# Token-mixing products as row tiles, the values' products moved into the attention steps, and a reciprocal split in two parts

**Trace summary.** How to read it: one execution, slowest core, us unless ns; L and a number is a source line. 1 busy time by engine, 2 the same in 40 slices (tenths; PEclk the granted TensorE clock), 3 DMA queues, 4 the chain that set the end, 5 groups by cost and what they waited for, 6 DMA issues and landing times.

```text
span 760.1 us, 9895 instructions
## 1 busy us (share of the span) xinstructions
PE 660.9 (87%) x3944; PEld 422.4 (56%) x3944; DVE 486.3 (64%) x649; ACT 313.7 (41%) x459; POOL 216.0 (28%) x247
## 2 busy tenths in 40 slices
PE   4898897688977999999889999798977889799986
PEld 2344445466745666666547774344455567667754
DVE  3528879965676776767515356359699765766752
ACT  2231231233416775657544543220421335486651
POOL 1133845331002231221023243216744220121100
PEclk9899998889979999999979999999989799999999
DMA  9600000000010000000000013000000000000000
GB/s 340 273 1 0 1 0 1 1 1 1 1 63 2 2 3 3 2 1 2 2 1 1 1 56 125 1 0 1 0 1 0 1 1 1 0 4 3 16 17 28
DMA packets 4693, 18.18 MB, mean 24 GB/s; under 512 B 1188, under 2 KB 2726, under 8 KB 3496
## 3 DMA queue, kind: packets, MB, share of 16 engines
q1 hardware_dynamic: 4648, 17.55, 6.2%
HBM read 16.24 MB, written 1.05 MB: 23 GB/s over the span
## 4 chain that ended last, share of the span: by engine, by line
PE 62%; DVE 28%; ACT 5%; issue 3%; DMA 1%; SPq 0%; POOL 0%; DVEq 0%
PE PS L613 6%; PE PS L468 5%; PE PS L844 5%; PE PS L469 5%; DVE mx L1275 4%; DVE PS L1081 4%; PE PS L858 4%; PE PS L800 3%; PE PS L825 3%; PE PS L530 3%; PE PS L724 2%; PE PS L715 2%; PE PS L877 2%; PE PS L734 2%; DVE xm L1051 2%
## 5 line engine op out<-in xcount | busy, mean ns | idle before, releaser
L1275 DVE TENSOR_REDUCE mx<-PS 128x2 f32<-128x1024 f32 (+1 forms) x96 | 117.2, 1221 | 49.1 <-PE PS L800 35.5
L1565 ACT ACTIVATE probs<-PS 128x1024 f32<-128x1024 f32 x96 | 98.0, 1021 | 59.8 <-PE PS L825 59.6
L1777 POOL CAST mxs<-mx 128x8 fp32r<-128x8 f32 x32 | 6.1, 191 | 202.9 <-DVE mx L1275 202.9
L844 PE MATMUL PS<-probs,vp 128*32 128x256 f32 x768 | 52.9, 395 | 0.0
L587 PE MATMUL PS<-vhi,sel 128*128 128x512 f32 x64 | 38.6, 602 | 16.5 <-DVE xc L1096 4.9
L1707 POOL TENSOR_TENSOR xm<-xm,xaP 128x1024 f32<-128x1024 f32 x20 | 44.3, 2229 | 23.7 <-DVE xm L1051 23.7
L825 PE MATMUL PS<-qst,kst 64*128 64x256 f32 x384 | 41.0, 291 | 9.9 <-ACT probs L1565 8.8
L1081 DVE TENSOR_TENSOR PS<-PS,kS 128x512 f32<-128x512 f32 x64 | 43.6, 687 | 9.4 <-PE PS L590 9.3
L825 PEld LDWEIGHTS PS<-qst,kst 64*128 64x128 f32 x384 | 33.9, 189 | 17.7 <-ACT probs L1565 12.7
L1715 POOL TENSOR_TENSOR sq<-sq,rr 128x512 f32<-128x512 f32 x16 | 20.4, 1277 | 81.1 <-DVE sq L1096 81.1
L468 PE MATMUL PS<-xm,wr 128*128 128x512 f32 x72 | 38.7, 620 | 5.3 <-DVE xm L1051 4.4
(11 more groups left out here) (215 smaller groups left out, 1523.9 us busy)
## 6 DMA issues: line engine op xcount, KB each, us to landing
wa<-in_wa SPq DMA_DIRECT2D x1, 3328.0 KB, 23.9
wr<-in_w SPq DMA_DIRECT2D x3, 1024.0 KB, 5.0
xm<-in_sel SPq DMA_DIRECT2D x1, 1536.0 KB, 10.5
wr<-in_w SPq DMA_DIRECT2D x1, 1280.0 KB, 13.2
wa<-in_wa SPq DMA_DIRECT2D x1, 1280.0 KB, 7.3
wr<-in_w SPq DMA_DIRECT2D x1, 1152.0 KB, 5.2
X<-in_x SPq DMA_DIRECT2D x2, 512.0 KB, 5.4
C<-in_ctx SPq DMA_DIRECT2D x1, 1024.0 KB, 16.8
```

The costliest lines, as they stand in the source:

```text
L844: last = mm(PS[32 * h:32 * h + 32, 4, (G % 2) * SEQ:(G % 2 + 1) * SEQ], vp[:, place, block + kt, head * VW:head * VW + 32], probs[:, G % 2 ...
L1275: v.tensor_reduce(out, got, AX_X, ALU.max).then_inc(s.max_ready, 1)
L1565: a(probs[:, G % 2, kk, t].rearrange("p e i q -> p e (i q)"), PS[:, 0:2, :], ACT.Exp)\
```

**Old kernel.**

- time, median of 3 runs: 762.39 us (759.33 to 762.67)
- profiled execution, its own time: 762.05 us
- its span: 760.1 us
- granted TensorE clock, mean: 0.953
- PE busy: 660.9 us (87%), 3944 instructions
- PEld (weight load) busy: 422.4 us (56%)
- DVE (VectorE) busy: 486.3 us (64%)
- ACT (ScalarE) busy: 313.7 us (41%)
- POOL (GpSimd) busy: 216.0 us (28%)
- chain that ended last, by engine: PE 62%, DVE 28%, ACT 5%, issue 3%

**Computes.**

```python
# blocks 0 and 2 (b=4, l=256, e=256, h=32 heads of s_=8)
xa = _ln(x, ln1_w, ln1_b)
sx = jnp.concatenate([state[:, 1:2] - xa[:, :1], xa[:, :-1] - xa[:, 1:]], axis=1)
xxx = jnp.tanh((xa + sx * maa_x) @ maa_w1).reshape(b, l, 5, 32)     # e -> 5 x 32
xxx = jnp.einsum('blfd,fde->blfe', xxx, maa_w2)                     # 32 -> e, five times
xm = xa[:, :, None] + sx[:, :, None] * (maa_stack + xxx)
xk, xw, xv, xr, xg = (xm[:, :, j] for j in range(5))
w = jnp.exp(-jnp.exp(time_decay + jnp.tanh(xw @ td_w1) @ td_w2))    # e -> 64 -> e
r, k, v, g = xr @ Wr.T, xk @ Wk.T, xv @ Wv.T, silu(xg @ Wg.T)
# per head: out = r (u * k v + s);  s = k v + w s  along the 256 tokens
x1 = x + group_norm(out) * g @ Wo.T
xc = _ln(x1); x = x1 + sigmoid(xr2 @ Wfr.T) * (square(relu(xk2 @ Wfk.T)) @ Wfv.T)
# blocks 1 and 3 (16 heads of 16)
q, k, v = latents @ q_w, h @ k_w, h @ v_w
attn = softmax(where(mask, q k / scale, -inf))
x = (attn @ v) @ out_w + ...
```

**Change tried.** For half 0 the second `maa1` product (the fifth mixing input, 32 rows) is made as four 32-column tiles of 128 tokens each, and the products with maa_w2 take only the 32 rows that are not zero: eight of 512 tokens from different row groups, and for the fifth input eight of 128 tokens from four row groups. Half 1 keeps the full-width form. The first pair of these is now issued before `maa1` of half 1. The decay's two upward products take 64 rows each, with the weights held twice. The values' projections of all batches move into the attention steps, in both attentions (`early_v` is gone). The reciprocal of the softmax denominators is split into a high and a low fp32r part by two new VectorE operations, and each float32 product that spreads it becomes two fp32r products. Two `begin` turns fewer stand between the last finish stages.

```diff
 CSIZES = dict(mean=P, eps=1, y_eps=1, token_pick=BLOCKS * P, head_mean=P, head_sum=P, reduce=2 * 32, ident=P,
-              head_pick=CH * P, any_pick=P, blocks=BLOCKS, sum_pick=GROUPS * P, head_var=CH * 32, sums=32, key_aug=1, query_aug=1)
-RSIZES = dict(spread=S * P, k_high=4 * P, k_low=4 * P, q_high=4 * P, q_low=4 * P)
+              head_pick=CH * P, any_pick=P, blocks=BLOCKS, head_var=CH * 32, sums=32, key_aug=1, query_aug=1)
+RSIZES = dict(spread=S * P, k_high=4 * P, k_low=4 * P, q_high=4 * P, q_low=4 * P, sum_pick=GROUPS * P)
 A1_VECS = dict(q_b=CH, k_b=CH, o_b=CH, norm=CH, b1=MT, b2=CH, v_b=DIM)
...
 PE_END = (["last"] + ["first"] + ["last"] + ["first"] + ["last"] + ["begin"] + ["last"] * 7 + ["begin"] * 2 +
-    ["last"] * 2 + ["begin"] + ["last"] * 2 + ["begin"] + ["last"] * 4)
-DVE_END = (["last"] * 2 + ["first"] * 2 + ["last"] * 11 + ["begin"] + ["last"] * 3 + ["begin"] + ["last"] * 2)
+    ["last"] * 8)
+DVE_END = (["last"] * 2 + ["first"] * 2 + ["last"] * 15 + ["begin"] + ["last"])
 ACT_END = (["first"] * 12 + ["last"] * 4 + ["begin"] * 2 + ["last"] * 4 + ["begin"] + ["last"] * 4)
...
+        MIXED = (CH * (MIX - 1) + 1, CH * MIX)
+        def mixed(ly, hf, j, c):
+            base = sum(MIXED) * ly + (MIXED[0] if hf == 1 else 0)
+            if hf == 1:
+                return base + CH * j + c + 1
+            return base + (2 * CH * (j // 2) + 2 * c + j % 2 if j < MIX - 1 else CH * (MIX - 1)) + 1
         def tok(t):
...
                         (2, 2): (more, [("k", b + 1, 0, 1)]), (2, 3): (more, [("q", b + 1, 0)]),
-                        (3, 0): (late, [("v", b, 0, 0)]), (3, 1): (late, [("v", b, 0, 1)]),
-                        (3, 2): (late, [("v", b, 1, 0)]), (3, 3): (late, [("v", b, 1, 1)])}
+                        (3, 0): (inside, [("v", b, 0, 0)]), (3, 1): (inside, [("v", b, 0, 1)]),
+                        (3, 2): (inside, [("v", b, 1, 0)]), (3, 3): (inside, [("v", b, 1, 1)])}
                 return rows[g, i][1] if rows[g, i][0] else []
             if i == 0:
                 return []
-            rows = {0: [(old >= 0, ("sum", old)), (own, ("q", b, 1))],
+            rows = {0: [(old >= 0, ("sum", old)), (inside, ("v", b, 0, 0)), (inside, ("v", b, 0, 1)), (own, ("q", b, 1))],
                     1: [(old >= 0, ("den", old, 0)), (old >= 0, ("den", old, 1)), (more, ("k", b + 1, 0, 0))],
...
             first = [("q", 0, 0), ("q", 0, 1), ("k", 0, 0), ("k", 0, 1)]
-            first += [("v", b, i) for b in early_v(at) for i in range(keys(at) // SEQ)]
             uses, ends = list(first), list(first)
...
                 pe.wait_ge(s.xin_ready, CH * (st + 1))
-                for m in range(2):
+                for m in range(1 + hf):
                     last = over_channels(B + 2 + m, lambda kt: W("maa1", kt, m * P), lambda kt: xc[:, CH * hf + kt])
+                if hf == 0:
+                    for q in range(BLOCKS):
+                        for kt in range(CH):
+                            last = mm(PS[32 * q:32 * q + 32, B + 3, 0:P], W("maa1", kt, P, LORA),
+                                      xc[:, kt, q * P:(q + 1) * P], start=kt == 0, stop=kt == CH - 1,
+                                      skip_group_check=True)
                 last.then_inc(s.maa1_ready, 1)
+            def mixes_in_tiles(ly):
+                st = HALVES * ly
+                for pair in range(2):
+                    for c in range(CH):
+                        for j in (2 * pair, 2 * pair + 1):
+                            i, rows = CH * j + c, slice(LORA * j, LORA * (j + 1))
+                            if i >= 4:
+                                pe.wait_ge(s.dx_ready, MIX * CH * st + i - 3)
+                            mm(PS[:, i % 4, :], wr[rows, WOFF["maa2"] + j * DIM + c * P:][:, 0:P],
+                               sq[rows, 0], start=True, stop=True).then_inc(s.mix_ready, 1)
+                    yield
+                if ly == 0:
+                    pe.wait_ge(s.th_ready, HALVES)
+                else:
+                    pe.wait_ge(s.normed, NORMS + HALVES)
+                for c in range(CH):
+                    for q in range(BLOCKS):
+                        rows = slice(LORA * q, LORA * (q + 1))
+                        last = mm(PS[:, 4 + q, c * P:(c + 1) * P], wr[rows, WOFF["maa2"] + 4 * DIM + c * P:][:, 0:P],
+                                  sq[rows, 1, 0:P], start=True, stop=True)
+                last.then_inc(s.mix_ready, 1)
+                yield
             def projections(ly, hf):
                 st, B = HALVES * ly + hf, 4 * hf
                 pe.wait_ge(s.th_ready, st + 1)
                 if st == 0:
                     pe.wait_ge(s.ld_w0m, 16)
-                for i in range(MIX * CH):
+                if hf == 0:
+                    yield from mixes_in_tiles(ly)
+                for i in range(MIX * CH if hf == 1 else 0):
                     j, c = divmod(i, CH)
...
                 for c in range(CH):
-                    last = mm(PS[:, B + c, :], wr[:, WOFF["td2"] + c * P:][:, 0:P], rst[:, hf], start=True, stop=True)
+                    rows = slice(64 * c, 64 * c + 64)
+                    last = mm(PS[:, B + c, :], wr[rows, WOFF["td2"] + c * P:][:, 0:P], rst[rows, hf], start=True, stop=True)
                 last.then_inc(s.w_ready, 1)
...
                     maa1(ly, 0)
+                    next(project)
                     maa1(ly, 1)
                 else:
-                    for stage in (norm1, project, norm1, project, project, norm1, project, project, project):
+                    for stage in (norm1, project, norm1, project, norm1, project, project):
                         next(stage)
...
                     yield
-                for b in early_v(at):
-                    for i in range(len(srcs)):
-                        for t in range(2):
-                            project_v(b, i, t)
-                    if b % (at + 1) == at:
-                        yield
                 pe.wait_ge(s.x_out, BATCH * (at + 1))
...
-                        emptied("sum", ob)
+                        pe.wait_ge(s.rlow_ready, BATCH * at + ob + 1)
                         bank = use("den", ob, i)
                         for og in (2 * i, 2 * i + 1):
-                            last = mm(PS[:, bank, og % 2 * SEQ:(og % 2 + 1) * SEQ], K("sum_pick", og), rden[:, :],
-                                      start=True, stop=True)
+                            out = PS[:, bank, og % 2 * SEQ:(og % 2 + 1) * SEQ]
+                            mm(out, R("sum_pick", og), rhigh[:, :], start=True, stop=False)
+                            last = mm(out, R("sum_pick", og), rlow[:, :], start=False, stop=True)
                         last.then_inc(s.ring_ready, 1)
...
                     j, c = divmod(i, CH)
-                    dve.wait_ge(s.mix_ready, MIX * CH * st + i + 1)
-                    v.scalar_tensor_tensor(xm[:, j, c], PS[:, B + i % 4, :], vcol(ly, RWKV_VECS[3 + j], c),
-                                           sx[:, CH * hf + c], ALU.add, ALU.mult).then_inc(s.dx_ready, 1)
+                    dve.wait_ge(s.mix_ready, mixed(ly, hf, j, c))
+                    out, got, shift_in = xm[:, j, c], PS[:, B + i % 4, :], sx[:, CH * hf + c]
+                    if hf == 0 and j == MIX - 1:
+                        out, shift_in = (t.rearrange("p (q t) -> p q t", q=BLOCKS) for t in (out, shift_in))
+                        got = PS[:, 4:8, c * P:(c + 1) * P]
+                    v.scalar_tensor_tensor(out, got, vcol(ly, RWKV_VECS[3 + j], c), shift_in, ALU.add, ALU.mult)\
+                        .then_inc(s.dx_ready, 1)
                     if c == 1:
...
                         last.then_inc(free, 1)
+                        wait_read(dve, at, "sum", ob)
+                        v.tensor_copy(rhigh[:, :], rden[:, :]).then_inc(s.rhigh_ready, 1)
+                        dve.wait_ge(s.rhigh_ready, BATCH * at + ob + 1)
+                        v.tensor_tensor(rlow[:, :], rden[:, :], rhigh[:, :].bitcast(F32), ALU.subtract)\
+                            .then_inc(s.rlow_ready, 1)
+                yield
                 dve.wait_ge(s.ones_ready, at + 1)
-                for b in early_v(at):
-                    for i in range(KT // 2):
-                        keep_v(b, i)
-                    if b % (at + 1) == at:
-                        yield
                 dve.wait_ge(s.ld_mask, 32 * (at + 1))
...
                         maximum(0)
+                        if has(at, k - 1, "v"):
+                            keep_v(b, 0)
                         if k < ATT_STEPS:
...
                 act.wait_ge(s.maa1_ready, st + 1)
-                a(half(sq, hf), PS[:, B + 2:B + 4, :], ACT.Tanh).then_inc(s.th_ready, 1)
+                n = HT + P if hf == 0 else 2 * HT
+                a(half(sq, hf).rearrange("p c t -> p (c t)")[:, 0:n], PS[:, B + 2:B + 4, :].rearrange("p c t -> p (c t)")[:, 0:n],
+                  ACT.Tanh).then_inc(s.th_ready, 1)
...
```

(22 more changed lines are left out.)

**Predicted.** The prediction took the kernel, where the change acts, as bound by TensorE's pace with VectorE in turn. Its terms, -4 -1.5 -1 -4.5 +2.5 = -8.5 us, gave 754 us, likely between 747 and 761.

**Outcome.** Slower: a run takes 1.7% more time than it did.

The changed kernel takes 773.89 us (median of 4 runs, 771.82 to 778.94) against 762.25 us for the kernel before (median of 4 runs, 759.33 to 762.67): ratio 1.0169, 95% interval 1.014 to 1.0198, slower by 11.6 us. The profiled execution took 771.82 us, with a span of 769.9 us.

What follows compares the result with a forecast made beforehand.

Steps and rivals of the forecast that it cites:

- The values inside the second attention: Second attention's steps: TensorE carries 7.3 us more, less the first batch's slack, a cost of 5.5 us.
- The values inside the first attention: First attention's steps: two batches more on VectorE, 3.7 us each, cost 7 us less some slack, 6 us.
- The finish: Before each attention: two value sets of 3.65 us leave, one on the chain; 4.5 us back twice, 9 us.
- The mixing tiles: Half 0's mixing in both blocks: VectorE starts earlier, bound by its own work; saves 4 us, then 1.5 us.
- The decay's tiles: The decay's upward products: narrower products save 1 us in all.
- The split reciprocal: Softmax denominators: fp32r products save 7.7 us over eight batches; less the added copy and subtraction, net minus 4.5 us.
- The term for the very end: Last batch's denominators: copy and subtraction after the reciprocals, estimated 0.75 us a batch, seen in full there.
- The adverse case: Finish doesn't shorten, steps pay 11.5 us in full, split exposed each time: about 767 us; slower by over 0.5%: 0.06.

**Why the prediction was wrong.**

The forecast was 754 us, faster by 8; measured were 773.89 us, slower by 11.6 us. The main cause of the slowdown is that the values' products moved into the attention steps: with them and the old order of the finish stages put back the kernel took 765.3 us, so 8.6 of the 11.6 us are theirs, and the rest is not clear of zero.

Of the 19.9 us between forecast and measurement the values are the smaller part. They were priced at 2.5 us in all, 6.1 us too little. The tiles, the decay and the split reciprocal were expected to save 11.0 us together; the kernel that has them and the values at their old place took 3.2 us more than the kernel before (765.30 against 762.12 us), some 14 us off. Taken back one at a time they don't add up to that: with full-width mixing the kernel took 1.5 us less than the changed one, with float32 spreads 7.8 us more. The granted clock is lower with the values put back too, 0.933 to 0.940 in ten runs against 0.953 to 0.957 before. From 0.940 of 762.6 us and 0.953 of 760.1 us, an estimated 92 us were at half clock against 71 us, at most 10 us of TensorE's time. Which of the parts costs how much of it stays open.

- **The values inside the second attention, priced at 5.5 us.** It grew from 79.8 to 89.0 us, by 9.2 us, although the split saves there (it took 90.2 us with float32 spreads). The step had counted only TensorE's work. That part holds roughly: 3.6 us stay once the wait is gone, an estimated 4.8 without the split's 1.2 us. It left out that the values take one of three PSUM banks, that VectorE empties it only after the next maximum, and that TensorE's next key stack needs it (it stands for 1.44 us behind that copy). With the copy ahead of the maximum the second attention took 83.4 us and the kernel 768.12 us. The wait was thus 5.6 us, the largest single piece, and one exchange of two VectorE instructions removes it.
- **The values inside the first attention, priced at 6 us.** Steps are measured from first maximum to first maximum. The second batch's step with the values grew from 7.51 to 10.67 us, that of the first batch not at all (9.69 and 9.53 us): 3.2 us. With the values put back the second batch's is 7.51 us again. The prediction's price per batch, 3.7 us, was near; that the first batch's would be free was missed. The attention as a whole does not show it: 153.0 us before, 155.3 after, 155.8 with the values put back, where the clock was lower (0.92 against 0.97).
- **The finish, expected to give 9 us back.** The two finishes gave 0.9 us and took 1.8 us. The feed-forward products do start earlier, at 194.07 instead of 197.41 us and at 634.49 instead of 639.23 us. But TensorE now stands for 2.3 to 2.7 us between small products, the clock falls to 1.2 GHz, and the 48 instructions take 12.90 and 12.85 us instead of 10.64. In the second finish the first batch's values come just ahead of the first maximum besides. That the low clock goes when the pauses are filled was shown: with unread products in their place the 32 first of these instructions took 7.07 us instead of 9.38 us, and the second finish was 1.6 us shorter with 7.3 us more work in it. The first finish got no shorter by it, so the clock is not all that keeps it long. The Trainium skill, TensorE: Matmul & The Clock Gate, section "A second HAM failure mode: psum-queue depth-cycling", tells of a bf16 kernel whose array idles briefly and often between groups of matmuls as it cycles through PSUM banks, and so swings between its two clocks; the trace here shows the same two levels behind fewer and longer pauses, of 2.30 and 2.59 us in the second finish.
- **The mixing tiles, expected to save 4 us in the first block and 1.5 us in the second.** The tiles do run side by side (four products of 512 tokens in 1.99 us, where ten took 8.75 us), as the Trainium skill says of row tiles (TensorE: Matmul & The Clock Gate, "Part 3: Packing small matmuls — row/col tiling"). The first mixed product starts 3.1 us earlier, at 29.80 us and not at about 28.5, and the last one ends 1.8 us earlier (39.52 against 41.35 us). VectorE became the bound, as foreseen, with one pause of 2.62 us. What was missed is what a TensorE that waits 3.23 us does next: it ran the following products at half clock (2.05 us for a pair of passes, 1.13 us with a filler in the pause), and the first scan came 0.5 us later than before. With the full-width products back it started 0.9 us earlier and the kernel took 772.4 us, its interval overlapping the changed kernel's: no gain of the tiles is left. In the second block the stretch stayed at 42.2 us, at a granted clock of 0.88 (462 to 504 us) against 0.96 before (465 to 507 us).
- **The decay's tiles, 1 us.** They were not run alone. Both stretches of scans are 0.7 us shorter, but the kernel with the values put back has the same tiles and took 93.7 and 91.3 us for them, against 92.0 and 92.7 us before; so no run shows this term.
- **The split reciprocal, a gain of 4.5 us.** The direction was right: with the float32 products back the kernel took 781.72 us. The size is open, since 6.3 of the 9.7 us by which its profile is longer lie in mixing stretches without reciprocals. The stretches with reciprocals alone, less 1.5 us ahead of the first of them, give an estimated gain of 1.6 us (1.1 + 1.6 + 1.2 - 2.3). The term for the very end was mis-sized: the copy and subtraction cost 0.74 us as estimated, but TensorE's longer pause also costs the clock, and the last outputs take 5.87 instead of 3.71 us; the last stretch is 2.3 us longer.

The adverse case had named both halves, a finish that doesn't shorten and steps that pay in full, and was given too little weight. At 767 us it too counted on the tiles.

**What to carry to other kernels.**

Work that fills another engine's waits isn't free to move: where it stood, TensorE here was left with pauses and the next products ran at half clock, and where it went, it took a buffer of the ring. Before a piece is put into a ring, see which later piece gets its bank and what stands ahead of the instruction that empties it; put that instruction where its engine is idle. Judge a shortened TensorE stretch by the products behind it: if the other engine sets the pace there, the time saved becomes a pause.

**What the runs showed of the hardware that was not expected.**

- TensorE's pause ahead of the last denominators was 1.89 us in the two kernels with float32 spreads (the one before and the changed one with float32 put back), and the last 16 instructions took 3.71 us in both. It was 2.68 us in the six with the split reciprocal; in all of them a stretch at half clock came behind it, and those instructions took 5.14 to 5.87 us.
- The length of a pause alone does not tell what follows. In the changed kernel one of 1.36 us (213.79 to 215.15 us) had a stretch at half clock behind it (granted clock 0.50 from 216 to 225 us), one of 2.23 us (583.37 to 585.60 us) full clock (1.00 to 591 us).
- From the last scan to the first maximum of the second attention the granted clock was 0.89 or 0.90 in all five profiles in which nothing stood in place of the values' products, and 0.97 to 0.99 in the three in which the values or unread products stood there (in the first block 0.92 or 0.93 against 0.99).
- Executions with identical instructions up to the first scan reached it 3.7 to 4.1 us apart, by where the clock was low. Kernels a few us apart can't be told from each other by one profile each.
- In the first finish, 7.3 us of unread products cost 0.3 us; in the second they gave 1.6 us back.
